# Second buffers for both loads of the rows, gate weights in four column groups, another order of steps, and 100 waits at the start of TensorE

**Profile.** How to read it: one execution, slowest core, us unless ns; L and a number is a source line. 1 busy time by engine, 2 the same in 40 slices (tenths; PEclk the granted TensorE clock), 3 DMA queues, 4 the chain that set the end, 5 groups by cost and what they waited for, 6 DMA issues and landing times.

```text
span 455.7 us, 8003 instructions
## 1 busy us (share of the span) xinstructions
PE 426.7 (94%) x3218; PEld 364.9 (80%) x3218; DVE 261.2 (57%) x550; ACT 219.0 (48%) x369; POOL 106.6 (23%) x99
## 2 busy tenths in 40 slices
PE   2995999999999999999998999989999999999993
PEld 1563777877788778899988899888997998998972
DVE  4476789548862788982472653825537237255370
ACT  5446486354453423464543644736437155354470
POOL 1047889314201000054000154030200300201001
PEclk9999699999999999999999999999999999999997
DMA  8987431800000099855999999999999697830000
GB/s 265 265 267 227 138 93 46 252 2 0 1 1 2 2 335 387 314 159 149 323 387 380 369 377 363 389 385 367 341 362 346 219 315 286 290 138 21 0 1 28
DMA packets 47734, 97.90 MB, mean 215 GB/s; under 512 B 3601, under 2 KB 3875, under 8 KB 47692
## 3 DMA queue, kind: packets, MB, share of 16 engines
q1 hardware_dynamic: 44110, 88.99, 56.6%
q0 software_dynamic: 2592, 6.47, 4.7%
q10 hardware_dynamic: 990, 1.84, 1.5%
HBM read 87.06 MB, written 10.99 MB: 215 GB/s over the span
## 4 chain that ended last, share of the span: by engine, by line
PE 82%; DMA 7%; DVE 7%; issue 1%; ACT 1%; SPq 1%; POOL 0%; DVEq 0%; POOLq 0%; ACTq 0%
PE ps_s L1020 33%; PE ps_p L1020 24%; PE ps_t L1020 22%; DMA xt<-in_x 7%; DVE stats L746 2%; PE ps_t L1077 1%; PE ps_p L1216 1%; DVE nbias L755 1%; PE ps_t L1161 1%; DVE dsb L817 1%; DVE wout_lo L760 1%; DVE ssb L832 1%; DVE mv L748 0%; SPq L417 0%; DVE h L841 0%
## 5 line engine op out<-in xcount | busy, mean ns | idle before, releaser
L1020 PE MATMUL ps_s<-xTe,ring 128*128 128x150 f32 x1024 | 134.6, 291 | 3.6 <-issue 2.9
L1020 PEld LDWEIGHTS ps_s<-xTe,ring 128*128 128x128 f32 x1024 | 131.7, 189 | 6.0 <-issue 6.0
L760 DVE TENSOR_TENSOR wout_lo<-ring,wout_hi 128x512 fp32r<-128x512 f32 x128 | 84.3, 689 | 23.8 <-ACT wout_hi L711 23.3
L711 ACT ACTIVATE wout_hi<-ring 128x512 fp32r<-128x512 f32 x128 | 78.6, 626 | 6.8 <-PE ps_t L1020 3.4
L721 ACT ACTIVATE hmT<-ps_s 128x600 f32<-128x600 f32 x32 | 21.5, 671 | 109.7 <-PE ps_s L1020 109.7
L760 DVE TENSOR_TENSOR hm_lo<-hmT,hm_hi 128x512 fp32r<-128x512 f32 x32 | 22.1, 690 | 76.0 <-ACT hm_hi L715 76.0
L1020 PE MATMUL ps_t<-wout_hi,hm_hi 128*128 128x512 f32 x128 | 51.7, 404 | 0.5 <-DVE wout_lo L760 0.5
L1020 PE MATMUL ps_t<-wout_lo,hm_hi 128*128 128x512 f32 x128 | 50.0, 391 | 0.0
L1020 PE MATMUL ps_t<-wout_hi,hm_lo 128*128 128x512 f32 x128 | 50.0, 390 | 0.0
L573 POOL DMA_INDIRECT out<-eorow,to_idx x8 | 8.1, 1015 | 143.9 <-DVE eorow L989 73.2
L1020 PE MATMUL ps_p<-wtok_hi,xT_hi 128*120 128x512 f32 x64 | 28.4, 443 | 11.5 <-DVE wtok_lo L767 8.9
(11 more groups left out here) (169 smaller groups left out, 704.8 us busy)
## 6 DMA issues: line engine op xcount, KB each, us to landing
ring<-in_wi SPq DMA_DIRECT2D x32, 1024.0 KB, 15.1
ring<-in_wout SPq DMA_DIRECT2D x32, 1024.0 KB, 15.6
xq<-in_x_cols SPq DMA_DIRECT2D x8, 480.0 KB, 4.2
xt<-in_x SPq DMA_DIRECT2D x8, 480.0 KB, 5.9
xs_rows<-vsb SPq DMA_DIRECT2D x8, 301.2 KB, 5.0
raw<-in_w_tok SPq DMA_DIRECT2D x4, 512.0 KB, 6.8
out<-h SPq DMA_DIRECT2D x8, 240.0 KB, 8.1
h_rows<-h SPq DMA_DIRECT2D x8, 240.0 KB, 8.1
```

The lines of the kernel that those rows point to most:

```text
L711: nc.scalar.activation(wouts[0][:, n % WB], ring[s][:, n % 4], ACT.Copy).then_inc(wo_hi, 1)
L760: return nc.vector.tensor_tensor(lo, src, hi.bitcast(F32), ALU.subtract)
L1020: return nc.tensor.matmul(o, a, b, start=first, stop=last, **kw)
```

**Starting point.**

- median of 3 runs: 456.93 us (455.43 to 458.74)
- the profiled execution's own time: 457.48 us
- its span: 455.7 us
- PE busy: 426.7 us, 94% of the span
- DVE busy: 261.2 us, 57%
- ACT busy: 219.0 us, 48%
- POOL busy: 106.6 us, 23%
- mean granted clock of PE: 0.983
- moved by the DMA queues: 97.90 MB, 215 GB/s over the span
- chain that ended last: PE 82%, DMA 7%, DVE 7%

**Reference program.**

```python
# x: (64, 250, 64); 15 patches of 16 x 64 = 1024 inputs in each of 64 rows: 960 tokens, 512 wide
x = x[:, :n_patch * TIN, :].reshape(bsz, n_patch, TIN * F)
h = layer_norm(layer_norm(x, g1, b1) @ W + b, g2, b2)
a = _layernorm(h)                        # linear attention, 16 heads of 32
q, k, v = elu(a @ Wq.T) + 1, elu(a @ Wk.T) + 1, a @ Wv.T
z = 1.0 / (einsum('bhtd,bhd->bht', q, k.sum(axis=2)) + 1e-06)
h = h + einsum('bhtd,bhde,bht->bhte', q, kv, z) @ Wo.T
t = _layernorm(h)                        # 8 experts of 512 x 2048 x 512, capacity 150
logits = t @ gate_weight.T
top1, probs = argmax(logits), softmax(logits)
rank = place of a token among those of its expert; tokens from rank 150 on are dropped
h = h + probs[top1] * gelu(t_dispatched @ wi[top1]) @ wo[top1]
```

**Patch.**

- xt and xq get a second buffer each. xt alternates. xq uses buffers 0, 1, 0, 1, 0, 0, 0, 0, since the second one lies in the memory of vsb (the values of attention), which is in use later. The loads for tile 1 are issued at the start, and those that follow are issued one tile earlier where the buffers allow it.
- The gate was 4 products per tile with the turned tokens (128 x 120) as weights and 8 columns moving. Now the gate weights (128 x 32, of which 24 columns are zeros) are the weights, the 120 tokens move, and the four products go to four column groups of the array and four groups of partitions of PSUM. ACT copies the result (128 x 120) out (gate_part), and one more product with a matrix of ones and zeros adds the four groups up and turns them back (gate_sum).
- The order of the steps is another.
- PE begins with 100 waits on a semaphore that POOL sets in its first instruction.

```diff
--- before.py
+++ after.py
@@ -55,97 +55,99 @@
 PLAN = {
...
...
-    "a_stats": (40.08, 48.09, 50.83, 56.45, 70.55, 74.03, 107.92, 111.58,),
...
+    "a_stats": (40.08, 44.63, 50.83, 56.45, 72.97, 76.37, 107.22, 111.69,),
     "a_turn": (43.66, 53.04, 56.27, 62.29, 100.97, 104.20, 113.50, 115.68,),
...
-    "dispatch": (196.28, 201.22, 203.44, 206.11, 207.15, 208.48, 209.52, 210.56,),
...
+    "dispatch": (194.31, 195.98, 202.07, 203.11, 204.49, 205.82, 207.47, 208.69,),
...
-    "gate": (156.79, 165.80, 176.63, 179.16, 182.38, 194.80, 197.44, 205.12,),
-    "gate_copy": (159.38, 169.16, 178.73, 181.04, 185.88, 196.69, 198.93, 206.41,),
+    "gate": (156.79, 165.44, 175.90, 178.56, 184.21, 193.48, 195.64, 204.15,),
+    "gate_copy": (159.22, 171.15, 178.82, 181.60, 188.30, 195.90, 197.58, 208.43,),
...
+    "gate_part": (157.39, 166.04, 176.50, 179.46, 184.81, 194.38, 196.34, 204.75,),
+    "gate_sum": (158.67, 169.05, 178.27, 180.64, 186.09, 195.35, 197.02, 205.53,),
...
-    "t_turn": (121.55, 163.45, 172.86, 173.35, 180.15, 189.98, 195.79, 202.95,),
...
+    "t_turn": (152.17, 163.09, 170.88, 176.24, 180.93, 188.66, 193.82, 201.58,),
...
-    "x_rec": (22.27, 25.60, 32.01, 42.45, 47.56, 59.10, 73.07, 76.37,),
...
-    "x_stats": (17.09, 23.00, 29.08, 36.73, 44.63, 52.73, 59.76, 66.11,),
+    "x_rec": (24.79, 25.82, 32.01, 42.45, 48.99, 59.10, 67.90, 71.97,),
...
+    "x_stats": (17.09, 23.00, 29.08, 36.73, 45.77, 52.73, 59.76, 66.11,),
...
@@ -160,6 +162,8 @@
     return order
 
 
+
+FILL = 100
 
 CO_SEL = 0
 CO_MASK = CO_SEL + P
@@ -171,7 +175,8 @@
 CO_TOK = CO_OFF + E
 CO_Q4 = CO_TOK + NT
 CO_MEAN = CO_Q4 + 1
-CO_N = CO_MEAN + 1
+CO_IND = CO_MEAN + 1
+CO_N = CO_IND + E
 
 
 def constants():
@@ -189,6 +194,7 @@
     c[:TT, CO_TOK:CO_TOK + NT] = XS_ROWS + s[:, None] + TT * np.arange(NT)[None]
     c[:, CO_Q4] = KC * TOKENS + r // DH
     c[:, CO_MEAN] = -1.0 / C
+    c[:, CO_IND:CO_IND + E] = r[:, None] % DH == np.arange(E)[None]
     return c
 
 
@@ -249,8 +255,8 @@
         at[0] = end
         wos = halves("wo", [P, KC, C])
         rows_at = at[0]
-        xq = place("xq", [P, KX, TT])
-        xt = place("xt", [TT, IN_DIM])
+        xq0 = place("xq0", [P, KX, TT])
+        xt0 = place("xt0", [TT, IN_DIM])
         xT_at = at[0]
         xT = halves("xT", [P, KX, TT])
         an = place("an", [TT, C])
@@ -262,12 +268,14 @@
         at[0] = end
         bcst = place("bcst", [TT, 3, C])
         vec = place("vec", [P, 2 * KX])
-        gsb = place("gsb", [P, KC, E])
+        gsb = place("gsb", [P, KC, DH])
         mv = place("mv", [TT, 4, NT, 2])
         rstd, nbias = place("rstd", [TT, 4, NT]), place("nbias", [TT, 4, NT])
         stats = place("stats", [TT, 4, 2, 6])
         std = place("std", [TT, 4, NT])
+        ksum_at = at[0]
         ksum = place("ksum", [P, 2 * KC, HT // NPATCH])
+        gp = nc.alloc_sbuf_tensor_at("gp", [P, TT], F32, offset=ksum_at)
         anT_at = at[0]
         anT = halves("anT", [P, KC, HT])
         stage_at = at[0]
@@ -279,6 +287,7 @@
         attT_at = at[0]
         attT = halves("attT", [P, KC, TT])
         t2T = place("t2T", [P, KC, TT])
+        vsb_at = at[0]
         vsb = place("vsb", [TT, NT, C])
 
         end, at[0] = at[0], anT_at
@@ -294,7 +303,16 @@
 
         at[0] = stage_at
         raw = [place(f"raw{s}", [P, KC, C]) for s in range(3)]
-        assert at[0] <= end - 4 * NT * C, "the staging reaches into vsb"
+        xt1 = place("xt1", [TT, IN_DIM])
+        assert at[0] <= attT_at, "the staging reaches into the column sums"
+
+        xq1 = nc.alloc_sbuf_tensor_at("xq1", [P, KX, TT], F32, offset=vsb_at)
+        assert KX * TT <= 2 * C
+        xts, xqs = (xt0, xt1), (xq0, xq1)
+
+        XQ_AT = (0, 1, 0, 1, 0, 0, 0, 0)
+        XQ_LOADS = [XQ_AT[:t + 1].count(XQ_AT[t]) for t in range(NT)]
+        XQ_AFTER = {t: max(u for u in range(t) if XQ_AT[u] == XQ_AT[t]) for t in range(2, NT)}
 
         at[0] = shared
         ring = [place(f"ring{s}", [P, KC, C]) for s in range(SLOTS)]
@@ -326,7 +344,8 @@
         z_out, z_set = sem("z_out"), sem("z_set")
         w_in = [sem(f"w_in{n}") for n in range(6)]
         wt_in = [sem(f"wt_in{n}") for n in range(4)]
-        x_in, xq_in, gains_in, pairs_in = sem("x_in"), sem("xq_in"), sem("gains_in"), sem("pairs_in")
+        x_in, xq_in = [sem(f"x_in{u}") for u in range(2)], [sem(f"xq_in{u}") for u in range(2)]
+        gains_in, pairs_in = sem("gains_in"), sem("pairs_in")
         slot_in = [sem(f"slot_in{s}") for s in range(SLOTS)]
         scat, h2_out, eo_out = sem("scat"), sem("h2_out"), [sem("eo_out0"), sem("eo_out1")]
         meta_in, res_in = sem("meta_in"), [sem("res_in0"), sem("res_in1")]
@@ -343,6 +362,7 @@
         ks_rdy, kq_rdy, den_ps, den_sb, den_inv, bc_ps, qn_rdy, s_ps, s_sb, n_ps, att_hi, att_lo = (sem(n) for n in (
             "ks_rdy", "kq_rdy", "den_ps", "den_sb", "den_inv", "bc_ps", "qn_rdy", "s_ps", "s_sb", "n_ps", "att_hi", "att_lo"))
         oh0_rdy, h_fix, h_scale = sem("oh0_rdy"), sem("h_fix"), sem("h_scale")
+        gate_clear, gp_ps, gp_sb = sem("gate_clear"), sem("gp_ps"), sem("gp_sb")
         gate_mean, gate_mid, row0_sb = sem("gate_mean"), sem("gate_mid"), sem("row0_sb")
         rec_rdy = [sem(f"rec_rdy{r}") for r in range(4)]
         wo_ps, h2_rdy, t_norm, tT_ps, tT_sb, g_ps, lg_sb = (sem(n) for n in (
@@ -417,14 +437,14 @@
                 sp.dma_start(raw[n // 2][:, half], weights[n // 2][:, half]).then_inc(wt_in[n], 16)
 
             def load_x(t):
-                if t >= 1:
-                    sp.wait_ge(mv_rdy[0], t)
-                sp.dma_start(xt[:], x_t[t]).then_inc(x_in, 16)
+                if t >= 2:
+                    sp.wait_ge(mv_rdy[0], t - 1)
+                sp.dma_start(xts[t % 2][:], x_t[t]).then_inc(x_in[t % 2], 16)
 
             def load_xq(t):
-                if t >= 1:
-                    sp.wait_ge(xT_lo, 2 * t)
-                sp.dma_start(xq[:], x_cols[t]).then_inc(xq_in, 16)
+                if t >= 2:
+                    sp.wait_ge(xT_lo, 2 * (XQ_AFTER[t] + 1))
+                sp.dma_start(xqs[XQ_AT[t]][:], x_cols[t]).then_inc(xq_in[XQ_AT[t]], 16)
 
             load_xq(0)
             sp.dma_start(vec[:], cols).then_inc(vec_in, 16)
@@ -434,12 +454,16 @@
             load_x(0)
             sp.dma_start(fst[:], first).then_inc(fst_in, 16)
             sp.dma_start(gb[:], g2b2b[:, 2]).then_inc(gb_in, 16)
+            load_xq(1)
+            load_x(1)
             for step, i in schedule:
-                if step == "x_stats" and i + 1 < NT:
-                    load_x(i + 1)
+                if step == "x_stats" and i + 2 < NT:
+                    load_x(i + 2)
                 elif step == "xT_lo" and i % 2 == 1 and i // 2 + 1 < NT:
                     t = i // 2 + 1
-                    load_xq(t)
+                    for u, tile in XQ_AFTER.items():
+                        if tile == t - 1:
+                            load_xq(u)
                     if t == 1:
                         sp.dma_start(bcst[:, 0:2], g2b2b[0, 0:2].partition_broadcast(TT)).then_inc(gains_in, 16)
                         load_w(2)
@@ -449,7 +473,7 @@
                         load_w(t + 1)
                     elif t == 4:
                         sp.dma_start(cst[:], consts).then_inc(c_in, 16)
-                        sp.dma_start(gsb[:], gate.rearrange("(k p) e -> p k e", p=P)).then_inc(gate_in, 16)
+                        sp.dma_start(gsb[:, :, 0:E], gate.rearrange("(k p) e -> p k e", p=P)).then_inc(gate_in, 16)
                         sp.wait_ge(w_lo, KC)
                         load_w(5)
             sp.wait_ge(z_set, 1)
@@ -499,6 +523,7 @@
         def _(pool):
 
             nc.gpsimd.memset(vsb[:, NT - 3:NT], 0.0).then_inc(z_set, 1)
+            nc.gpsimd.memset(gsb[:, :, E:DH], 0.0).then_inc(gate_clear, 1)
             for step, i in schedule:
                 if step == "h_fix":
 
@@ -524,6 +549,8 @@
                     per = lambda a: a.rearrange("p (b s) -> p b s", s=NPATCH)
                     pool.wait_ge(ks_rdy, i + 1)
                     pool.wait_ge(qk_sb, 2 * i + 2)
+                    if i == 0:
+                        pool.wait_ge(mv_rdy[0], NT)
                     if g == 1:
                         pool.wait_ge(h_ps, NT)
                     nc.gpsimd.tensor_tensor(per(kqs[g][:, m]), per(qTs[g][:, m]),
@@ -638,10 +665,11 @@
                 elif step == "xT_hi":
 
                     t, b = i // 2, i % 2
-                    act.wait_ge(xq_in, 16 * (t + 1))
+                    act.wait_ge(xq_in[XQ_AT[t]], 16 * XQ_LOADS[t])
                     if t >= 1:
                         act.wait_ge((h_mid, h_ps)[b], t)
-                    nc.scalar.activation(xT[0][:, KC * b:KC * (b + 1)], xq[:, KC * b:KC * (b + 1)], ACT.Copy).then_inc(xT_hi, 1)
+                    nc.scalar.activation(xT[0][:, KC * b:KC * (b + 1)],
+                                         xqs[XQ_AT[t]][:, KC * b:KC * (b + 1)], ACT.Copy).then_inc(xT_hi, 1)
```

(122 more changed lines are left out.)

6 lines of the change are left out of this document (3 added, 3 removed).

**Effect.** The kernel now needs 2.1% more time.

The change made the kernel slower: 465.95 us median (464.02 to 468.85, 4 runs) against 456.41 us beside it, a ratio of 1.0207 with a 95% interval of 1.0137 to 1.0277.

A forecast was written before the change was run, and what follows sets the result against it. The prediction took TensorE to bound nearly all of the kernel. Gains of 3.5 (token stage), 1.5 (clock) and 3 us (gate) sum to 8 us, nothing for the new order: 449.0 us, range 444 to 455.

The forecast's parts named there:

- The 100 waits fall into TensorE's first 8.9 us, where it waits for weights anyway: Start of TensorE: the added met waits run while it waits for weights, so no cost was counted for them.
- Second buffers remove the waits for the rows: 3.5 us: Token stage: second buffers bring the first turn of the normalised rows at about 42.3 instead of 46.21 us; 3.5 us net.
- 1.5 us of clock: After the token stage's idle time: 7.8 us of work ran at 0.50 clock; of 3.9 us possible, 1.5 counted.
- The new gate saves 3.6 us, of which 3 count: Gate: four products cost 0.26 us, closing sum 0.25, against 1.0; about 0.45 us for each of 8 tiles, 3 counted.
- The strongest way to be slower: Start and gates: early row loads delay the first weights, and the gates' longer chain leaves TensorE waiting; then 459 us.

**Why the prediction was wrong.**

**The main cause.** The kernel became 9.5 us slower (465.95 against 456.41 us) because the change put 83 instructions ahead of the experts' code on TensorE. At the end of each expert a branch skips 256 instructions for experts with at most 128 tokens, as five of the eight experts have. TensorE's code is loaded in blocks of 256 instructions (31 loads for some 7,900 instructions), and the shift brought three of the five taken branches to within 18 instructions behind a block's start. TensorE stood three times for 3.2 us where it landed, 9.6 us in all instead of 2.9 us, with no semaphore to name for it. Behind two of these gaps the granted clock fell, to 0.87 on average over 20 us after the first, and the next 64 matmuls took 11.15 and 10.09 us instead of 8.43 us. The expert stage took 251.1 us instead of 240.3 us.

Two runs show it. The old kernel with only 83 instructions of met waits ahead took 470.14 us, against 458.08 us without them on the same chip, with the same three gaps and an expert stage of 251.5 us. The changed kernel with 40 instructions more took 457.23 us, against the same 458.08 us, with gaps of 3.1 us and an expert stage of 240.7 us. The places of the gaps fit the blocks as well: counted in steps of 256 instructions from one gap of the old kernel, block ends fall after 33, 14, 17, 34 and 37 matmuls behind five other skips in three kernels, and the gaps were there.

**"The 100 waits fall into TensorE's first 8.9 us, where it waits for weights anyway", so they cost nothing.** This is the step that failed. About their own time it was right: the first product started at 8.0 us. But what instructions cost is not only the time in which they run. They move all code behind them, and the forecast took the 240 us of the experts as unchanged because no line of theirs was. The waits are 50 of the 83 instructions; the new gate is the other 33. Taking only the waits out brought back about half of the loss: that kernel took 462.07 us, 1.0097 of the old kernel instead of 1.0207, with two gaps of 3.69 and 3.41 us in other places.

**"Second buffers remove the waits for the rows: 3.5 us", and 1.5 us of clock.** This step missed too. The loads were asked for earlier, but the DMA engines were taken for 0.85 of the first 45 us already, and for 0.97 after. The load of row tile 2 was asked for 9.3 us earlier and landed at 30.44 instead of 30.34 us. VectorE waited 3.4 instead of 7.7 us for the rows, and ScalarE 7.7 instead of 3.4 us for the columns. The constants, whose load had taken 5.1 us, took 14.4 us and became a wait of 1.1 us of their own. The first turn of the normalised rows came at 45.59 us, not at 42.3 as forecast (before: 46.21). The clock gave nothing back: from 35 to 55 us the granted clock was 0.74 in both kernels. With the gaps held constant, the changed kernel took 457.74 us with the old loads and 457.23 us with the early ones.

**"The new gate saves 3.6 us, of which 3 count."** Right in kind, wrong in size. (Its own terms, 1.0 - 0.26 - 0.25 us, give 0.49 us for each tile; it wrote about 0.45, from which the 3.6 us come.) TensorE's busy time in the gates fell from 7.73 to 5.89 us, by 1.8 us: the products took 0.41 us for each tile where the forecast had 0.26, and the closing sum 0.33 us where it had 0.25. The stretch that holds them was 1.4 us shorter than with the old gate.

**The strongest way to be slower** named the early loads, which would delay the first weights, and the gates' longer chain, for 459 us. Neither was the loss: the first product started at 8.0 us, earlier than before (8.9 us), and the stretch with the gates became shorter. With the gaps at their old size and 180 waits in place of 100, the changed kernel is within 0.4% of the old one (457.23 against 458.08 us, and 457.45 against 456.0 us in a second comparison). The new order of the steps was not run by itself, so what it is worth within this sum stays open.

**What to carry to other kernels.**

When a change adds or removes instructions on an engine that later takes branches, look at the waits with no releaser behind each branch before you judge the change: a few instructions may move a block's edge, and here this was worth some 10 us, more than all the parts that were meant to bring something. Compare two versions of such a kernel with the code at the same place in its blocks; already met waits are a cheap means for it (0.11 us each instruction here, and no later first product as long as the engine waits there anyway). And before a second buffer is counted as a gain, read the DMA share of that stretch: here it was 0.85, and asking earlier mostly made each load take longer (12.6 instead of 5.9 us for the rows, in the median).

**What the runs showed of the hardware.**

- From the moment in which a skip landed in a block until the first instruction of the next block ran, it took 5.65 and 5.76 us in the kernel before (235.90 to 241.55, 294.66 to 300.42), 5.72 and 5.83 us in the changed kernel without the waits, and 5.27 to 6.08 us in eight windows of the four runs with the branches 40 instructions behind those of the changed kernel. Products that fill less than this leave a gap of the rest. In all twelve windows the DMA engines were taken throughout (a share of 1.01 to 1.05). Where the share was 0.02, at the last skip of the kernel without the waits, about 3 us sufficed: the 23 matmuls up to the block's end left no gap.
- A gap of 3.1 to 3.7 us in a TensorE that was otherwise busy was mostly followed by the lower clock (0.50), but not always. It was behind two of three gaps in the changed kernel, all three in the old kernel with 83 instructions ahead, and one of two without the waits; behind the third gap of the changed kernel 128 matmuls took 16.61 us, as where there was no gap. What decides this was not tried.
- Two waits that are already met are packed into one instruction, and TensorE took 0.108 us for each such instruction (15.45 - 12.00 us for 32 of them; 83, 90 and 122 of them held the first product until 11.23, 12.00 and 15.45 us). The 50 of the change were over before the first product, which started at 8.0 us, and at 7.7 us without them.
